# Masked attention scores on half the array's rows, with the row maximum subtracted by GpSimd

**Profiler page.** How to read it: one execution, slowest core, us unless ns; L and a number is a source line. 1 busy time by engine, 2 the same in 40 slices (tenths; PEclk the granted TensorE clock), 3 DMA queues, 4 the chain that set the end, 5 groups by cost and what they waited for, 6 DMA issues and landing times.

```text
span 124.0 us, 2435 instructions; the slowest of 8 cores (122.5 to 124.0 us)
## 1 busy us (share of the span) xinstructions
PE 112.6 (91%) x878; PEld 75.8 (61%) x878; DVE 93.9 (76%) x188; ACT 78.0 (63%) x198; POOL 58.6 (47%) x66
## 2 busy tenths in 40 slices
PE   6948999999999999989999999898798987999990
PEld 5725556655668657668857656574424844777970
DVE  0023658999979985289728999998999998999642
ACT  0407479938687796996685692564139805778970
POOL 8005275992000000049449799799999920000051
PEclk9999999999999999999999999999999999999999
DMA  2999998100000000000000000000000000000013
GB/s 66 233 274 301 400 323 305 56 0 5 0 3 3 5 0 5 0 0 0 0 8 0 0 0 0 0 0 0 0 5 3 0 3 0 0 5 0 0 42 127
DMA packets 3484, 6.73 MB, mean 54 GB/s; under 512 B 1040, under 2 KB 1936, under 8 KB 3216
## 3 DMA queue, kind: packets, MB, share of 16 engines
q1 hardware_dynamic: 2880, 6.17, 15.4%
q10 hardware_dynamic: 592, 0.41, 1.2%
HBM read 6.05 MB, written 0.52 MB: 53 GB/s over the span
## 4 chain that ended last, share of the span: by engine, by line
PE 45%; DVE 23%; POOL 9%; ACT 8%; DMA 6%; issue 6%; SPq 1%; DVEq 0%; POOLq 0%
PE bank L283 42%; DMA w_sb<-w 6%; POOL wide L1167 6%; DVE mx L635 4%; DVE wide L639 3%; DVE stat L658 3%; PE bank L346 2%; DVE wide L756 2%; POOL small L1155 2%; DVE mid L686 1%; DVE mid L792 1%; DVE mid L778 1%; POOL mid L1183 1%; DVE wide L614 1%; DVE stat L660 1%
## 5 line engine op out<-in xcount | busy, mean ns | idle before, releaser
L283 PE MATMUL bank<-mid,w_sb 128*128 128x256 f32 (+3 forms) x160 | 27.0, 357 | 1.5 <-ACT mid L945 0.7
L283 PEld LDWEIGHTS bank<-mid,w_sb 128*128 128x128 f32 (+2 forms) x160 | 20.9, 183 | 8.5 <-issue 3.7
L1185 POOL TENSOR_TENSOR mid<-mid,xn 128x512 f32<-128x512 f32 x8 | 9.8, 1227 | 26.1 <-DVE mid L724 25.7
L756 DVE TENSOR_TENSOR_SCAN wide<-bank,wide 128x512 f32<-128x512 f32 x16 | 18.5, 1205 | 0.3
L1167 POOL TENSOR_TENSOR wide<-small,wide 128x1024 f32<-128x1024 f32 x7 | 16.3, 2360 | 0.7 <-DVE wide L756 0.7
L283 PE MATMUL bank<-wide 128*128 128x512 f32 x32 | 16.0, 608 | 0.5 <-issue 0.4
L283 PE MATMUL bank<-w_sb,mid 128*128 128x256 f32 x64 | 15.6, 384 | 0.4 <-DVE mid L774 0.3
L635 DVE TENSOR_REDUCE mx<-bank 128x8 f32<-128x512 f32 x16 | 11.0, 685 | 3.6 <-PE bank L283 3.5
L283 PEld LDWEIGHTS bank<-w_sb,mid 128*128 128x128 f32 x64 | 11.6, 190 | 3.1 <-ACT mid L965 0.8
L639 DVE TENSOR_TENSOR wide<-bank,mx 128x512 f32<-128x512 f32 x16 | 11.1, 692 | 1.1
L747 DVE TENSOR_TENSOR wide<-small,bank 128x1008 f32<-128x1008 f32 x8 | 9.5, 1190 | 2.9 <-PE bank L283 2.9
(11 more groups left out here) (113 smaller groups left out, 199.9 us busy)
## 6 DMA issues: line engine op xcount, KB each, us to landing
w_sb<-w SPq DMA_DIRECT2D x1, 1536.0 KB, 14.0
w_sb<-w SPq DMA_DIRECT2D x1, 1120.0 KB, 11.3
small<-cT SPq DMA_DIRECT2D x2, 256.0 KB, 5.6
small<-xT SPq DMA_DIRECT2D x2, 256.0 KB, 6.8
w_sb<-w SPq DMA_DIRECT2D x2, 256.0 KB, 8.7
xb<-xtok SPq DMA_DIRECT2D x2, 256.0 KB, 9.6
out<-mid SPq DMA_DIRECT2D x4, 128.0 KB, 1.7
rowv_sb<-rowv SPq DMA_DIRECT2D x1, 384.0 KB, 8.6
```

What stands on the lines that cost most here:

```text
L283: return nc.tensor.matmul(out, lhsT, rhs, start=start, stop=stop, skip_group_check=True)
L756: v.tensor_tensor_scan(column(T[i]["a"], j), T[i]["bank"][0][:, :], column(T[i]["a"], j), 0.0, ALU.mult, ALU.add).then_inc(S["s"], 1)
L1185: g.tensor_tensor(seqs(T[i]["mix"][n]), seqs(T[i]["mix"][n]), now(T[i]["xn1"][:, :]), ALU.add)\
```

**Old kernel.**

- median of 3 runs: 125.88 us (125.74 to 125.98)
- span of the profiled execution: 124.0 us (the cores: 122.5 to 124.0)
- granted TensorE clock: 1.00 of full speed
- busy: TensorE, VectorE, ScalarE, GpSimd: 112.6, 93.9, 78.0, 58.6 us
- chain that ended last, by engine: TensorE 45%, VectorE 23%, GpSimd 9%, ScalarE 8%, DMA 6%
- score products (L283, 128x512): 16.0 us in all
- maximum (L635), 16: 685 ns each
- subtraction (L639), 16: 692 ns each
- block-diagonal keys on GpSimd (L1079), 6: 1117 ns each
- copies of the identity (L864), 2: 1044 ns each

**Reference program.**

```python
q = hidden_state @ Wq + bq
k = encoder_hidden_state @ Wk + bk
v = encoder_hidden_state @ Wv + bv
q = q.reshape(b, l, KVH, GROUPS, HD).transpose(0, 2, 3, 1, 4)   # 8 kv heads, 4 queries each, HD = 8
scores = jnp.einsum('bkgld,bksd->bkgls', q, k) * scale
scores = scores + encoder_attention_mask[:, :, None, :, :]
attn = jax.nn.softmax(scores, axis=-1)
out = jnp.einsum('bkgls,bksd->bkgld', attn, v)
x = out @ Wo + bo + hidden_state
...
return (x - mu) * jax.lax.rsqrt(var + EPS) * gamma + beta
```

**Patch.**

- The score products use 64 rows: the queries of gp 0 and the keys lie on rows 0 to 63, those of gp 1 and a second copy of the keys on rows 64 to 127. Both banks of a sequence are issued together, on separate rows of the array.
- The mask (now in its own tile, on 128 partitions) is added by VectorE, from PSUM to SBUF. The maximum is taken from SBUF, and GpSimd subtracts it in SBUF. The next sequence's products wait for the masking and no longer for the subtraction.
- The queries leave PSUM in two ScalarE calls on 128 partitions per group instead of four on 64, and the identity is no longer copied.
- The key and value weights, the vectors, the block mask and the ones come in one load, the first of ScalarE's DMA queue. The q weights are its second; before they were the third of SyncE's.
- The lists of all engines are ordered anew.

```diff
-W0_COLS = {"wk": 128, "wv": 128, "bv": 64, "wq": 512, "wo": 512}
+W0_COLS = {"wk": 128, "wv": 128, "bv": 64, "vec": 2 * len(VEC), "bd": KV, "ones": VP, "wq": 512, "wo": 512}
...
             load_c(0)
             load_x(0)
-            load_w0(AT["wq"], AT["wo"], "wq_in")
             load_c(1)
             load_x(1)
...
-                    last = mm(T[i]["bank"][0][0:64, 0:TOK], Wc("wk", c, 0, 64), half(T[i]["c"], c), c == 0, c == 1)
+                    for h in range(2):
+                        last = mm(T[i]["bank"][0][64 * h:64 * h + 64, 0:TOK], Wc("wk", c, 0, 64), half(T[i]["c"], c),
+                                  c == 0, c == 1)
...
-            def qk(i, b, gp):
+            def qk(i, b):
                 t = T[i]
                 if b == 0:
-                    pe.wait_ge(S["q_ev" if gp == 0 else "q_ev2"], 2 * (i + 1))
-                    pe.wait_ge(S["eyes"], i + 1)
+                    pe.wait_ge(S["q_ev"], 2 * (i + 1))
                     pe.wait_ge(S["kbd"], i + 1)
                 else:
-                    pe.wait_ge(S["sub"], 8 * i + 2 * (b - 1) + gp + 1)
+                    pe.wait_ge(S["masked"], 8 * i + 2 * b)
                     pe.wait_ge(S["kbdg"], (NB - 1) * i + b)
-                n = (gp * NB + b) * P
-                mm(t["bank"][gp][:, :], t["q2"][:, n:n + P], t["kbd"][:, b * GROUP:(b + 1) * GROUP])\
-                    .then_inc(S["qk_mm"], 1)
+                for gp in range(2):
+                    rows = slice(64 * gp, 64 * gp + 64)
+                    mm(t["bank"][gp][:, :], t["q2"][rows, b * P:(b + 1) * P], t["kbd"][rows, b * GROUP:(b + 1) * GROUP])\
+                        .then_inc(S["qk_mm"], 1)
...
-            def softmax(i, b, gp):
...
-                v.tensor_reduce(m, sc, AXX, ALU.max).then_inc(S["mx"], 1)
                 if b >= 2:
                     dve.wait_ge(S["tr_mm"], n - 3)
-                dve.wait_ge(S["mx"], n + 1)
-                v.tensor_tensor(t["prob"][b % 2][:, gp * GROUP:(gp + 1) * GROUP].rearrange("p (k s) -> p k s", k=KV),
-                                sc, m.unsqueeze(2).broadcast_to([P, KV, L]), ALU.subtract).then_inc(S["sub"], 1)
+                v.tensor_tensor(heads(scores(T[i], b, gp)), heads(T[i]["bank"][gp][:, :]),
+                                T[i]["mk"][:, b * L:(b + 1) * L].unsqueeze(1).broadcast_to([P, KV, L]), ALU.add)\
+                    .then_inc(S["masked"], 1)
+
+            def maxf(i, b, gp):
+                n = 8 * i + 2 * b + gp
+                dve.wait_ge(S["masked"], n + 1)
+                v.tensor_reduce(maxima(T[i], b, gp), heads(scores(T[i], b, gp)), AXX, ALU.max).then_inc(S["mx"], 1)
...
+            def q_ev(i, h):
+                act.wait_ge(S["q_mm"], 2 * i + h + 1)
+                s.activation(queries(T[i])[:, :, h, :], seqs(T[i]["bank"][1 + 2 * h][:, 0:TOK]), ACT.Identity,
+                             bias=bqs[:, h:h + 1], scale=SCALE).then_inc(S["q_ev"], 1)
...
             act.dma_start(w0_sb[:, 0:AT["wq"]], w0[:, 0:AT["wq"]]).then_inc(S["wk_in"], 16)
-            act.dma_start(vec_sb[:, :], vec).then_inc(S["vec_in"], 16)
-            act.dma_start(T[0]["kT"][64:P, :], mask[0]).then_inc(D["m_in"][0], 16)
-            act.dma_start(cst[:, 0:EARLY], consts[:, 0:EARLY]).then_inc(S["cst_in"], 16)
-            act.dma_start(T[1]["kT"][64:P, :], mask[1]).then_inc(D["m_in"][1], 16)
+            act.dma_start(w0_sb[:, AT["wq"]:AT["wo"]], w0[:, AT["wq"]:AT["wo"]]).then_inc(S["wq_in"], 16)
+            act.dma_start(T[0]["mk"][:, :], mask[0]).then_inc(D["m_in"][0], 16)
+            act.dma_start(cst[:, 0:P], consts[:, 0:P]).then_inc(S["cst_in"], 16)
+            act.dma_start(T[1]["mk"][:, :], mask[1]).then_inc(D["m_in"][1], 16)
...
+            def sub(i, b, gp):
+                pool.wait_ge(S["mx"], 8 * i + 2 * b + gp + 1)
+                p = heads(scores(T[i], b, gp))
+                g.tensor_tensor(p, p, maxima(T[i], b, gp).unsqueeze(2).broadcast_to([P, KV, L]), ALU.subtract)\
+                    .then_inc(S["sub"], 1)
```

The starts of two lists, before and after, TensorE's and GpSimd's:

```diff
-            warm(0, 5); v_proj(0); k_proj(0); q_proj(0); k_proj(1); qk(0, 0, 0); qk(0, 0, 1); q_proj(1)
-            tr(0, 0, 0); qk(0, 1, 0); qk(0, 1, 1); tr(0, 0, 1); v_proj(1); qk(0, 2, 0); qk(0, 2, 1)
+            warm(0, 5); k_proj(0); v_proj(0); q_proj(0); qk(0, 0); k_proj(1); qk(0, 1); q_proj(1); tr(0, 0, 0)
+            qk(0, 2); tr(0, 0, 1); v_proj(1); tr(0, 1, 0); qk(0, 3); pv(0, 0); tr(0, 1, 1); qk(1, 0)
...
-            kbdg(0, 1); kbdg(0, 2); xbf(0); kbdg(0, 3); row2f(0); meanf(0); xbf(1); row1f(0); w1fold(0)
-            meanf(1); kbdg(1, 1); kbdg(1, 2); kbdg(1, 3); add_x(0, 1); add_x(0, 2); add_x(0, 3); row1f(1)
+            kbdg(0, 1); kbdg(0, 2); kbdg(0, 3); sub(0, 0, 0); sub(0, 0, 1); sub(0, 1, 0); sub(0, 1, 1)
+            kbdg(1, 1); sub(0, 2, 0); kbdg(1, 2); sub(0, 2, 1); sub(0, 3, 0); s8uf(0); sub(0, 3, 1)
+            sub(1, 0, 0); sub(1, 0, 1); xbf(0); sub(1, 1, 0); sub(1, 1, 1); sub(1, 2, 0); row1f(0); kbdg(1, 3)
+            sub(1, 2, 1); w1fold(0); sub(1, 3, 0); sub(1, 3, 1); meanf(0); xbf(1); row2f(0); meanf(1)
```

More of the change, by code:

```diff
@@ L66, with xattn_rwkv @@
 LOADS = ["c_in", "x_in", "xt_in", "m_in", "first_in", "rest_in", "out_st"]
-def xattn_rwkv(nc, xT, cT, xtok, mask, first, rest, consts, w0, w1, vec, rowv, outT):
+def xattn_rwkv(nc, xT, cT, xtok, mask, first, rest, consts, w0, w1, rowv, outT):
     ctx = ExitStack()
@@ L80, in xattn_rwkv @@
         cst = sb("cst", CONST_COLS)
-        bdmask = cst[:, 0:KV]
-        ones_bd = cst[:, KV:KV + VP]
-        C = {n: cst[:, KV + VP + k * P:KV + VP + (k + 1) * P] for k, n in enumerate(CONST)}
+        C = {n: cst[:, k * P:(k + 1) * P] for k, n in enumerate(CONST)}
         w0_sb = sb("w0_sb", sum(W0_COLS.values()))
@@ L171, in seqs, with queries, heads, scores @@
             return ap.rearrange("p (b t) -> p b t", t=L)
-        def queries(t, gp):
-            return t["q2"][0:64, 2 * gp * TOK:2 * (gp + 1) * TOK].rearrange("p (b h t) -> p b h t", b=NB, h=2)
+        def queries(t):
+            return t["q2"].rearrange("p (b h t) -> p b h t", b=NB, h=2)
+        def heads(ap):
+            return ap.rearrange("p (k s) -> p k s", k=KV)
+        def scores(t, b, gp):
+            return t["prob"][b % 2][:, gp * GROUP:(gp + 1) * GROUP]
+        def maxima(t, b, gp):
+            n = 2 * (b % 2) + gp
+            return t["mx"][:, n * KV:(n + 1) * KV]
         def now(ap):
@@ L302, in q_proj @@
                 pe.wait_ge(S["wq_in"], 16)
-                for gp in range(2):
+                for h in range(2):
                     for c in range(2):
-                        last = mm(T[i]["bank"][1 + 2 * gp][:, 0:TOK], Wc("wq", c, gp * P), half(T[i]["x"], c), c == 0, c == 1)
+                        last = mm(T[i]["bank"][1 + 2 * h][:, 0:TOK], Wc("wq", c, h * P), half(T[i]["x"], c), c == 0, c == 1)
                     last.then_inc(S["q_mm"], 1)
@@ L339, in tr @@
                 pe.wait_ge(S["exp"], n + 1)
+                if (i, b, gp) == (0, 0, 0):
+                    pe.wait_ge(S["cst_in"], 16)
                 if b == 0 and gp == 0:
@@ new lines, in _ @@
+            qk(0, 2); tr(0, 0, 1); v_proj(1); tr(0, 1, 0); qk(0, 3); pv(0, 0); tr(0, 1, 1); qk(1, 0)
+            tr(0, 2, 0); pv(0, 1); tr(0, 2, 1); qk(1, 1); tr(0, 3, 0); pv(0, 2); tr(0, 3, 1); tr(1, 0, 0)
+            qk(1, 2); pv(0, 3); tr(1, 0, 1); centerw(0); wo(0, 0); wo(0, 1); tr(1, 1, 0); pv(1, 0); tr(1, 1, 1)
+            qk(1, 3); tr(1, 2, 0); pv(1, 1); tr1(0, 0); tr(1, 2, 1); tr1(0, 1); w1mm(0); tr(1, 3, 0); pv(1, 2)
+            tr(1, 3, 1); w2mm(0, 0); w2mm(0, 1); w2mm(0, 2); w2mm(0, 3); pv(1, 3); w2mm(0, 4); wo(1, 0); v1mm(0)
@@ new lines, in _ @@
+            dec1(0); wo(1, 1); k1mm(0); r1mm(0); dec2(0); vrep(0, 0); tr1(1, 0); gmm(0); tr1(1, 1); vrep(0, 1)
+            w1mm(1); vrep(0, 2); w2mm(1, 0); w2mm(1, 1); w2mm(1, 2); w2mm(1, 3); vrep(0, 3); w2mm(1, 4); v1mm(1)
+            dec1(1); k1mm(1); r1mm(1); dec2(1); vrep(1, 0); rukmm(0); gmm(1); vrep(1, 1); acc(0, 0); vrep(1, 2)
+            acc(0, 1); wob(0, 0); varg(0, 0); wob(0, 1); varg(0, 1); vrep(1, 3); wo1(0, 0); wob(1, 0); wob(1, 1)
+            wo1(0, 1); rukmm(1); tr2(0, 0); acc(1, 0); acc(1, 1); varg(1, 0); varg(1, 1); frmm(0, 0); tr2(0, 1)
@@ L599, in _ @@
+            wo1(1, 0); fkmm(0, 0); wo1(1, 1); fkmm(0, 1); fvmm(0, 0); tr2(1, 0); frmm(0, 1); tr2(1, 1)
+            fvmm(0, 1); fkmm(1, 0); frmm(1, 0); fkmm(1, 1); frmm(1, 1); fvmm(1, 0); fvmm(1, 1)
         @block.vector
@@ L604, in k_ev @@
                 dve.wait_ge(S["k_mm"], i + 1)
-                v.tensor_scalar(T[i]["kT"][0:64, :], T[i]["bank"][0][0:64, 0:TOK], V("bk", 0)[0:64, :], None, ALU.add)\
-                    .then_inc(S["k_ev"], 1)
+                v.tensor_scalar(T[i]["kT"], T[i]["bank"][0][:, 0:TOK], V("bk", 0), None, ALU.add).then_inc(S["k_ev"], 1)
             def kbdf(i, b=0):
-                if i == 0:
-                    dve.wait_ge(S["cst_in"], 16)
                 dve.wait_ge(S["k_ev"], i + 1)
```

(82 more changed lines are left out.)

84 lines of the change are left out of this document (18 added, 66 removed).

**Forecast.** TensorE was taken to set the pace in overlapping attention, with VectorE the next limit. From 125.88 us, less 4.0 and 1.5 plus 1.0 gives 121.4; a looser loop's further 1 us gives 120.4, range 117.0 to 124.2.

**Outcome.** The kernel now needs 2.2% more time.

The change makes the kernel slower: 129.62 us against 125.93 us. The median of 129.62 counts two disturbed runs; by the other two (128.69 and 129.12 us) the ratio is 1.0219 (95% interval 1.018 to 1.026), so about 2.8 us.

The account below looks back on a forecast made before the run.

Parts of the forecast that it names:

- The renewed order behind attention: Engine lists after attention: reordering worth about nothing either way, since the stretch there does the same work.
- The products on 64 rows: Attention scores: a pair, run together in two banks, takes about 1.0 instead of 1.88 us, saving 6.8 us of TensorE.
- The gain in attention: Overlapping attention of both groups: 4.0 of TensorE's 6.8 us saved count, as VectorE has only 4.08 us idle.
- the longer way over GpSimd: Attention softmax: sixteen GpSimd subtractions in series, a bank's probabilities about 1 us later; +1.0 us in all.
- The start, 1.5 us off: Kernel start: q weights and mask constants come with another queue's first loads, identity copy gone; saves 1.5 us.
- 4.5 or 5.5: Attention and start: 4.0 and 1.5 us gained, 1.0 us lost; the looser loop may give a further 1 us.
- The rival named: Attention: maximum from SBUF slows from 0.69 to 1.22 us, 8.5 us more on VectorE, about 129 us; slower: chance 0.11.

**Why the prediction was wrong.**

**The main cause.** The prediction was 120.4 us, in a range of 117.0 to 124.2; the kernel took 129.62. The renewed order of the calls behind attention costs 4.6 to 5.2% of the time before, about 6 us, and the new work gains only 3.0%. With all of the change but that order the kernel takes 122.43 us (0.970 of before); with that order alone on the old kernel it takes 132.12 us (1.046). On the cores' timelines the order's cost is 4.25 us between the two groups' mixes (the products on 32 rows behind each group's layernorm), 2.3 us by a halved TensorE clock on some cores, of which the slowest sets the time, less 0.5 us in what follows.

**The step that failed: "The renewed order behind attention is worth about nothing either way, since the stretch there does the same work."** It was put at nothing and measured 6 us. The same work is not the same chain. In the kernel before, TensorE was busy 20.16 of the 20.53 us between the two groups' mixes, and each engine's list is served in order, so a call's place is its price. Group 1's path from layernorm to mixes was put behind other work three times: its rsqrt behind a copy that waits for TensorE, its first product behind the layernorm (w1) behind the gate product of 1.89 us and a second spread of v of 1.1 us, and its one-plus passes beside a GpSimd product of 2.35 us. By TensorE's own busy and idle time the second weighs most: the w1 product comes 3.59 us later, of which 3.2 us are work and 0.4 us waiting. The gate product that used to fill TensorE's wait in front of the mixes had moved ahead. With GpSimd made to wait for the one-plus passes, 1.45 us of the 4.25 us were gone and the time fell to 125.36 us; with the old order put back in this middle part alone, all of the 4.25 us were gone, the clock held, and it fell to 124.44 us. I had the lists in the diff and didn't follow group 1's chain through them.

**The clock, not thought of at all.** The wait left TensorE busy 0.22 of 1.50 us, after which it ran at half clock on three of the eight cores (20 instructions in 5.91 us against 3.77). With three dummy products in that gap, which bring nothing forward, the ratio to the kernel before fell from 1.022 to 1.004. With eight cores and the slowest one counting, a fall on some is a cost for all.

**The products on 64 rows: right, by two misses that cancel.** All sixteen take 9.0 instead of 16.0 us, 7.0 us saved where I said 6.8. But a pair takes 1.13 us where I said about 1.0, and before it cost 2.0 us on average and not the 1.88 of the row I read.

**The gain in attention less the longer way over GpSimd, 4.0 less 1.0 us: right in size, not in its reason.** From group 0's q product (which makes the queries) to group 0's mixes the kernel with the old order behind attention takes 39.50 us (8.58 to 48.08), the kernel before 42.53 us (8.82 to 51.35): 3.0 us, and 2.7 us on the quickest cores of the kernel before (42.18). I had the 4.0 us from VectorE running out of idle time. It did not: in the two attention stretches of the kernel after it is busy 12.60 of 14.10 us and 10.42 of 13.70 us, and TensorE 14.09 and 11.68. The longer way is there and larger than I said: the first bank's probabilities are ready 4.90 us behind the first score product instead of 3.22. But TensorE had the next scores and projections ahead of the first transpose and waited only 0.43 us meanwhile. So how the 3.0 us split between gain and latency is not shown, and that they match is in part luck.

**The start, 1.5 us off: mis-sized.** The q product starts only 0.24 us sooner (8.58 against 8.82). The first score product starts 1.07 us sooner (11.11 against 12.18); the 0.83 us beyond the q product's are part of the 3.0 us above. What ended last in front of it before was not the block mask's product, done at 11.27, but ScalarE's copy of the identity, to 12.08:

```profile
11.04 1.04 ACT L864 COPY wide<-cst 64x1024 f32<-64x1024 f32 x1
```

One key product of 1.0 us also moved from ahead of the first score product to behind it, so not all of the 1.07 us is a gain. Thus the whole new work brings group 0's mixes 3.3 us forward, where I had counted 4.5 or 5.5: without the new order behind attention the prediction would have been 2 us too low, and inside its range.

**The rival named, that the maximum, now read from SBUF, takes 1.22 us beside GpSimd: did not happen.** It took 680 ns in the mean and at most 689 ns on core 0, beside GpSimd's subtractions too. The 1.22 us had been read from a product with two inputs in SBUF, and the maximum has one. The rival's sum (125.88 + 4.4 + 1.0 - 1.5) gives 129.8 us and not the 129 that was written; that this is close to the measured time is chance. The mechanism behind that rival was real for other operations. VectorE's one-plus passes (one SBUF input, to SBUF) took 1.85 us beside a GpSimd product and 0.40 us when GpSimd was made to wait for them, which gave back 2.8% with the clock. The Trainium skill says both (SBUF — State Buffer, section "Who interferes with whom"): a `tensor_scalar` that runs in a two-port mode and a GpSimd operation exclude each other for a whole instruction, a VectorE operation with two SBUF inputs contends with a GpSimd operation that reads SBUF, and `tensor_reduce` never contends on this chip. These traces agree, with 1.85 against 0.40 us for the first, 1.22 against 0.69 us for the second and 680 against 685 ns for the last; which mode the passes ran in, they do not show.

**What stays open.** Why of eight cores with the same gap only three lose clock behind it. How the 2.8 us of the middle that remain, once GpSimd is held back, split between the rsqrt, the gate product and the other calls; the busy times point to TensorE's own moved work, but the calls were put back together only. The order inside attention was not tried apart from the new work.

**What to carry to other kernels.**

When a change alters the work and the order together, run the two apart: here one half was worth -3.0% and the other about +5%, and the sum hid both. A renewed order is judged by following the longest dependent chain of the later group through every engine's list, with two questions at each call: what in-order neighbour does it wait behind, and which engine that shares SBUF access with it runs beside it. Here 1.5 us of idle TensorE cost another 2.3 us by the clock of the slowest core, so keep filler work in front of such a wait; a product that is due anyway costs nothing extra.

**What the runs showed of the hardware.**

- Behind a gap of 1.5 us in which TensorE was busy 0.22 us, three cores ran at half clock for about 3 to 7 us, while the five others, with the same gap in the same execution, stayed at 1.00 there. It cost 2.3 us on cores 1 and 7, which were at half clock longest. With three matmuls of no use in the gap no core was below 0.995 in the profiled run and none below 0.986 in the nine others.
- In these traces it went with the operation whether VectorE was held up beside GpSimd. Stretched: `tensor_scalar` from SBUF to SBUF (two passes, 0.40 to 1.48 us and 0.40 to 1.85 us) and a product with two SBUF inputs (0.69 to 1.22 us). Not stretched, with GpSimd busy beside them: adding the mask from PSUM and SBUF (684 ns) and the maximum from SBUF (680 ns).
- The stretches between milestones repeat within 0.04 us over kernels and over cores at full clock (20.52 to 20.56 us with the old middle on all cores of four kernels; 24.78 to 24.80 us with the new one), where the ratios of whole runs have intervals of 0.4 to 0.8% to either side. A stretch is therefore a sharper measure than a time.
